# Local attention: projections woven between the first groups, values shared by head pairs, keep-busy products in the later groups' transposes

## The chip, the cores and the metric

The kernel runs on 8 cores of one Trainium2 chip. Two cores share one image of the batch of four; each works out its half of the result. The metric is the time of the slowest core in microseconds: the median of three runs before the change is 593.24 us (591.52 to 594.45).

Names of the engines in the rows: PE is TensorE, PEld its weight load, ACT is ScalarE, DVE is VectorE, POOL is GpSimd, SP is SyncE.

## The reference, cut to what matters

```python
x = x + mamba_gate(_gn(x))          # four scan directions
x = x + full_attention(_gn(x))      # 1024 x 1024 scores
x = x + local_attention(_gn(x))     # LAYER 0 below
x = x + local_attention(_gn(x))     # LAYER 1 below

def local_attention(x):             # 96 channels on a 32 x 32 image
    qkv = x @ qkv_w.T + qkv_b
    for branch, (K, d) in enumerate([(3, 1), (5, 2), (7, 3)]):   # two heads of 16 channels each
        attn = einsum(q * 16 ** -0.5, k at K x K neighbours, dilation d) + rpb
        y[branch] = einsum(softmax(attn), v at the same neighbours)
    return concatenate(y) @ proj_w.T + proj_b
```

`_gn` is a group norm over 32 groups of three channels. Every query pixel sees only the K x K pixels around it, with a step of 1, 2 or 3.

## The kernel before, in words

The change lies in the last hundred microseconds, where the two local layers run, each behind its norm. Layer 0 covers all 32 rows (14 groups of queries), layer 1 the half of the image that the core owns (8 groups).

**Norm.** DVE takes the statistics of the new image (L1662, L1667), PE averages them over the groups (L1353, L1357), ACT works out 1/sqrt (L1575, L1577), and DVE writes the normed image into a padded grid, tile `t_xnp` (L1682). Ahead of layer 1 DVE also selects the core's own half into `t_xf` (L1671).

**Units.** The queries and keys of a layer are projected in units: 13 in layer 0, 10 in layer 1. A unit is one bank of PSUM, filled by PE (`project`, L1427 to L1457) and copied to SBUF by ACT (L1611) or DVE (L1737), turn about; the kinds are `ka`, `qa` (branches 0 and 1) and `kb`, `qb` (branch 2). Unit n waits until unit n-4 is out of its bank. Then PE waits for all units of the layer (`all_units`, L1461).

**Windows.** POOL copies the pixels that a block of queries can see from `t_xnp` into `t_xw` (L1567), 41 windows in layer 0 and 25 in layer 1.

**Groups.** A group is up to four blocks of queries. Its steps, one behind the other: scores on PE (L1473, into bank `t_ps_u` or `t_ps_v`); bias and maximum on DVE (L1748, L1756); exponentials on ACT (L1620, four pairs of an ACTIVATE and the readout of its sum); reciprocal and scaling on DVE (L1763, L1772, tile `t_prn`); transposes on PE (L1500) and the copy of what they give on ACT (L1640, `t_pT`); the weighted sums on PE (L1523). The values of the group's windows are projected by PE (L1488) and copied by ACT (L1631, `t_vk`). In branch 2 of layer 0 (groups 8 to 13), and in groups 4 and 5 of layer 1, a group is one head alone, and the other head's group of the same windows follows it; each projects the values of both heads.

**Order.** It is written out by hand. PE: scores of groups 0 to 2, values of 0, and then for each g: scores of g+3, sums of g-1, transposes of g, values of g+1. ACT and DVE have lists of their own in the same sense. `keep_warm` (L1347) puts products of the identity with itself, whose result nobody reads, into PE's queue; in `group_turned` they stand ahead of the wait for the group's scaled weights. One product is two records in the trace.

Of the kernel before, what the change touches and what calls it, by code (L numbers as in the profile page):

```python
# [14 lines left out]
ALU = mybir.AluOpType  # L15
# [6 lines left out]
L = HW * HW  # L22
# [27 lines left out]
WARM_EACH = 0  # L50
WARM_GROUP = [{0: 8, 1: 4}, {0: 8, 1: 4}]
# [1130 lines left out]
YA_AFTER = [8, 4]  # L1182
GN_STEPS = 6
# [3 lines left out]
def attention(nc, d, kept):  # L1187
    x1, bst, gn, ident, gdev, eps, wqk, wv, side = kept
    with ExitStack() as ctx:
# [57 lines left out]
        unit_bank = [ps_u, ps_v, pT_bank, v_bank]  # L1247
# [70 lines left out]
        def all_units(eng, layer):  # L1318
            total = u0[layer] + len(LAYER_PLANS[layer].units)
            eng.wait_ge(unit_done[0], (total + 1) // 2)  # L1320
            eng.wait_ge(unit_done[1], total // 2)

        def unit_target(layer, n):
            which, first, w, parts = LAYER_PLANS[layer].units[n]
            out = {"qa": qa, "qb": qb, "ka": ka, "kb": kb}[which]
            return out[0:parts, first:first + w], unit_bank[(u0[layer] + n) % 4][0:parts, 0:w], \
                HD ** -0.5 if which[0] == "q" else 1.0
# [15 lines left out]
        def _(pe):  # L1343
# [81 lines left out]
            for layer, plan in enumerate(LAYER_PLANS):  # L1425
# [3 lines left out]
                def project(n):  # L1429
                    which, first, w, parts = plan.units[n]  # L1430
                    at = u0[layer] + n
# [47 lines left out]
                def group_values(g):  # L1479
                    grp, n = groups[g], g0[layer] + g  # L1480
                    nk, _, _ = size(grp)
                    if g:
                        pe.wait_ge(vk_done, n)
                    col = 12 * HP + 2 * grp.branch * HP
                    pe.wait_ge(xw_done, w0[layer] + grp.blocks[-1][2] + 1)
                    for i, (_, _, at) in enumerate(grp.blocks):
                        first = plan.windows[at][0]
                        mm = pe.matmul(v_bank[0:nk, i * 2 * HP:(i + 1) * 2 * HP], xw[:, first:first + nk],  # L1488
                                       wqkv[0:C + 1, layer, col:col + 2 * HP], start=True, stop=True)
                    mm.then_inc(nv_mm, 1)  # L1490

                def group_turned(g):
# [4 lines left out]
                    keep_warm(WARM_GROUP[layer].get(g, WARM_EACH))  # L1497
# [6 lines left out]
                def group_sums(g):  # L1504
# [4 lines left out]
                    pe.wait_ge(vk_done, n + 1)  # L1509
                    step = grp.branch + 1  # L1510
                    for i, ((r0, c0), _, _) in enumerate(grp.blocks):
                        for hd in range(2) if grp.head is None else [grp.head]:
# [4 lines left out]
                            for bank in range(2):  # L1517
                                rr = [r for r in at if (r0 + step * r) // (HW // 2) == bank]
                                if not rr:
# [5 lines left out]
                                    vk[0:nk, n % DEEP, i * 2 * HP + hd * HP:i * 2 * HP + (hd + 1) * HP],  # L1525
# [31 lines left out]
        def _(pool):  # L1557
            pool.memset(xnp[0:C, :], 0.0).then_inc(pad_set, 1)
            pool.memset(xnp[C:C + 1, :], 1.0).then_inc(pad_set, 1)
            for layer, plan in enumerate(LAYER_PLANS):  # L1560
# [3 lines left out]
                if layer:  # L1564
                    pool.wait_ge(nv_mm, g0[layer])
# [5 lines left out]
        def _(act):  # L1571
# [28 lines left out]
            for layer, plan in enumerate(LAYER_PLANS):  # L1600
# [6 lines left out]
                for n in range(len(plan.units)):  # L1607
                    if (u0[layer] + n) % 2 == 0:
                        dst, src, scale = unit_target(layer, n)
                        act.wait_ge(unit_mm, u0[layer] + n + 1)  # L1610
                        nc.scalar.mul(dst, src, scale).then_inc(unit_done[0], 1)  # L1611

# [12 lines left out]
                def values(g):  # L1625
                    grp, n = groups[g], g0[layer] + g
                    nk, nb = size(grp)[0], len(grp.blocks)
                    if n >= DEEP:
                        act.wait_ge(pv_mm, n - DEEP + 1)
                    act.wait_ge(nv_mm, n + 1)  # L1630
                    nc.scalar.copy(vk[0:nk, n % DEEP, 0:nb * 2 * HP], v_bank[0:nk, 0:nb * 2 * HP]).then_inc(vk_done, 1)  # L1631
# [27 lines left out]
        def _(dve):  # L1659
# [4 lines left out]
            def norm(n, src, dst):  # L1664
                base = NORM * n
                dve.wait_ge(gn, base + 2)
                dve.bn_aggr(mv[:, :], bst[:, :, :]).then_inc(gn, 1)  # L1667
                if n == LAYERS:
# [5 lines left out]
                dve.wait_ge(gmean_mm, n + 1)  # L1674
                dve.tensor_copy(gm[:, :], ps_u[0:C, 0:2]).then_inc(gn, 1)

                dve.wait_ge(gn, base + 4)
                dve.scalar_tensor_tensor(cvar[:, :], gm[:, 1:2], gm[:, 1:2], mv[:, 1:2], ALU.mult, ALU.add).then_inc(gn, 1)
# [50 lines left out]
            for layer, plan in enumerate(LAYER_PLANS):  # L1729
# [3 lines left out]
                for n in range(len(plan.units)):  # L1733
                    if (u0[layer] + n) % 2:
                        dst, src, scale = unit_target(layer, n)
                        dve.wait_ge(unit_mm, u0[layer] + n + 1)
                        dve.tensor_scalar(dst, src, scale, None, ALU.mult).then_inc(unit_done[1], 1)  # L1737
                dve.wait_ge(table_in[layer], 16)
# [38 lines left out]
                for g in range(3):  # L1777
                    biased(g)
                    top_of(g)
                    if g == 1:  # L1780
                        inverted(0)
                        scaled(0)
                for g in range(len(groups) - 1):
                    inverted(g + 1)
                    scaled(g + 1)
                    if g + 3 < len(groups):
                        biased(g + 3)
                        top_of(g + 3)
                if plan.cols > HALF:
# [189 lines left out]
```

## Time and profile before

| what | us |
|---|---|
| median of three runs | 593.24 |
| the profiled execution, its own time | 593.07 |
| its span on core 3, the slowest | 591.3 |
| spans of the other cores | 583.9 to 589.5 |
| PE busy on core 3 | 505.8 |
| DVE busy on core 3 | 454.6 |
| POOL busy on core 3 | 325.1 |
| ACT busy on core 3 | 296.6 |

The chain that ended last goes back from the last instruction through the two local layers and is PE almost throughout. The page's shares of busy time are means over the whole span, most of which is the scan; for the local layers the windows and the timeline below are read. A start time is counted from the start of the core's span.

### The profile page before, as it was taken

Reading aid. Unit: us, or ns where it says so; the run is one execution under the profiler, and the core shown is the slowest. Engines: PE = TensorE matmul, PEld = TensorE weight load, DVE = VectorE, ACT = ScalarE, POOL = GpSimd, SP = SyncE. Lnnn points to the kernel's source line nnn. Section 1 sums busy time; section 2 is a strip of 40 time slices with the busy share of each in tenths; the row PEclk is TensorE's granted clock in tenths of the full one; section 3 lists DMA queues with packets and bytes.
Section 4 is the critical chain, followed back from the end, with each engine's and each line's share of the span. In section 5 each row is a group of like instructions: output and inputs, shape, how many; then the busy total and the mean of one; then the engine's idle time right before and its main releaser. Section 6 shows DMA issues by size and latency. Waiting matters only on the chain. (4 is left out here: it accounts for less than half of the span.)

```text
span 591.3 us, 6988 instructions; the slowest of 8 cores (583.9 to 591.3 us)
## 1 busy us (share of the span) xinstructions
PE 505.8 (86%) x2426; PEld 267.5 (45%) x2426; DVE 454.6 (77%) x450; ACT 296.6 (50%) x565; POOL 325.1 (55%) x217
## 2 busy tenths in 40 slices
PE   4895696999997976799979776987999989999996
PEld 3432232323322322355323222542666786986794
DVE  1557799999999989899998999999834435553552
ACT  1558557356364483574576433443114524674274
POOL 3157699868975689889865987770330006000300
PEclk9897699999999999899978999999999998899888
DMA  8327855563574564745864377531115000000000
GB/s 200 81 59 133 191 150 152 145 177 90 157 189 136 136 148 110 177 112 147 182 162 106 93 188 182 144 104 37 40 39 199 1 1 1 3 1 1 3 1 14
DMA packets 22355, 61.99 MB, mean 105 GB/s; under 512 B 7184, under 2 KB 8016, under 8 KB 22064
## 3 DMA queue, kind: packets, MB, share of 16 engines
q1 hardware_dynamic: 21552, 60.36, 39.4%
q0 software_dynamic: 768, 1.18, 1.3%
q8 instruction: 19, 0.31, 0.2%
q14 instruction: 16, 0.13, 0.1%
HBM read 59.50 MB, written 1.25 MB: 103 GB/s over the span
## 5 line engine op out<-in xcount | busy, mean ns | idle before, releaser
L905 POOL TENSOR_TENSOR m_dBx<-m_dtx,m_brep 128x1024 f32<-128x1024 f32 x95 | 226.4, 2394 | 58.3 <-DMA m_brep<-bc 18.2
L488 PE MATMUL m_acc<-m_hst,ident 128*128 128x512 f32 x384 | 188.1, 614 | 1.6 <-DVE m_zs L1012 1.5
L703 ACT ACTIVATE m_dA<-m_dt,m_aneg 128x512 f32<-128x512 f32 x180 | 117.3, 682 | 133.7 <-DVE m_hst L1031 86.7
L1031 DVE TENSOR_TENSOR_SCAN m_hst<-m_dA,m_dBx 128x1024 f32<-128x1024 f32 x60 | 136.9, 2282 | 8.4 <-ACT m_dA L703 5.2
L1007 DVE TENSOR_TENSOR m_hst<-m_hst,m_crep 128x1024 f32<-128x1024 f32 x96 | 114.7, 1195 | 2.6 <-PE m_crep L474 2.6
L474 PE MATMUL m_crep<-m_cpart,m_pick 128*128 128x512 bf16 x192 | 60.1, 396 | 60.6 <-DVE m_hst L1007 55.4
L488 PEld LDWEIGHTS m_acc<-m_hst,ident 128*128 128x128 f32 x384 | 75.2, 197 | 67.1 <-issue 49.5
L1567 POOL COPY t_xw<-t_xnp 97x100 f32<-97x100 f32 (+2 forms) x66 | 15.5, 283 | 101.4 <-DVE t_xnp L1682 101.4
L474 PEld LDWEIGHTS m_crep<-m_cpart,m_pick 128*128 128x128 bf16 x192 | 11.9, 98 | 128.0 <-DVE m_hst L1007 98.4
L1038 DVE TENSOR_TENSOR_SCAN m_hst<-m_dA,m_hst,m_dBx 128x512 f32<-128x512 f32 x30 | 38.5, 1282 | 1.2 <-ACT m_dA L703 0.2
L1034 DVE TENSOR_TENSOR_SCAN m_hst<-m_dA,m_dBx 128x512 f32<-128x512 f32 x30 | 36.4, 1213 | 2.2 <-POOL m_dBx L905 2.2
L1620 ACT ACTIVATE t_pr<-t_sc,t_nmx 128x100 f32<-128x100 f32 (+3 forms) x78 | 28.8, 373 | 5.1 <-DVE t_nmx L1756 5.1
L869 POOL DMA_INDIRECT m_fe<-tok,m_idx x16 | 16.9, 1056 | 18.2 <-DMA tok<-m_dt 14.1
L407 PE MATMUL m_work<-m_seq,m_wconv 97*64 97x512 f32 x96 | 25.9, 618 | 0.0
L1027 DVE TENSOR_TENSOR_SCAN m_hst<-m_dAx,m_dBx 128x1024 f32<-128x1024 f32 x6 | 23.9, 3977 | 0.9 <-POOL m_dBx L905 0.9
L1347 PE MATMUL t_ps_t<-ident 128*128 128x128 f32 x140 | 23.0, 327 | 0.0
L1347 PEld LDWEIGHTS t_ps_t<-ident 128*128 128x128 f32 x140 | 20.9, 234 | 1.7 <-issue 1.5
L911 POOL DMA_INDIRECT m_tmp<-feat,m_inv x8 | 8.1, 1007 | 24.4 <-DMA feat<-m_fe 22.6
L1640 ACT COPY t_pT<-t_ps_t 100x512 f32<-100x512 f32 (+3 forms) x22 | 11.4, 519 | 18.3 <-PE t_ps_t L1500 18.2
L499 PEld LDWEIGHTS m_work<-m_wout,m_zs 128*128 128x128 f32 x84 | 14.5, 190 | 9.3 <-issue 7.4
L1488 PE MATMUL t_ps_t<-t_wqkv,t_xw 97*100 97x64 f32 (+2 forms) x156 | 17.8, 256 | 0.0
L499 PE MATMUL m_work<-m_wout,m_zs 128*128 128x192 f32 x84 | 16.5, 327 | 0.8 <-DVE m_zs L1051 0.8
(276 smaller groups left out, 722.5 us busy)
## 6 DMA issues: line engine op xcount, KB each, us to landing
m_brep<-bc SPq DMA_DIRECT2D x192, 256.0 KB, 4.3
t_table<-in_table SPq DMA_DIRECT2D x1, 1526.0 KB, 7.8
m_cw<-in_convw SPq DMA_DIRECT2D x2, 672.0 KB, 7.1
t_table<-in_table SPq DMA_DIRECT2D x1, 1045.5 KB, 10.1
m_cres<-m_bcs SPq DMA_DIRECT2D x6, 128.0 KB, 2.6
m_hst<-in_w_in SPq DMA_DIRECT2D x1, 672.0 KB, 5.8
m_wout<-in_wout SPq DMA_DIRECT2D x1, 576.0 KB, 10.4
m_brep<-in_inv_flip SPq DMA_DIRECT2D x1, 512.0 KB, 3.7
```

Source lines behind the costliest of these rows:

```text
L407: mm = pe.matmul(dst[LO * i:LO * i + LO], wconv[:, i, n, LO * j:LO * j + LO], seq[:, 2 * t + i, n + HALF * h:n + HALF * (h + 1)], start=n ...
L474: mm = pe.matmul(half(crep, h), pick[:, s, :, :].rearrange("p i m -> p (i m)"), half(cpart[:, t, :], h), start=True, stop=True)
L488: mm = pe.matmul(half(acc, h), ident[:, :], half(hst[:, g % H_RING, :], h), start=s == 0, stop=s == NS - 1)
L499: mm = pe.matmul(out[:, q * 2 * C:(q + 1) * 2 * C], y[:, j, bass.ts(2 * n + q, P)], wout[:, t, j, :], start=j == tiles[0], stop=j == tiles ...
L703: nc.scalar.activation(dA_half(q), half(dt[:, i % DT_RING, :], h), ACT.Exp, scale=aneg[:, t, j, s:s + 1]).then_inc(dA_done, 1)
L905: pool.tensor_tensor(dBx[:, g % B_RING, :], dtx[:, i % DTX_RING, :], brep[:, g % R_RING, :], ALU.mult).then_inc(dBx_done, 1)
L1007: dve.tensor_tensor(h, h, crep[:, :], ALU.mult).then_inc(hC_done, 1)
L1031: dve.tensor_tensor_scan(out, dA[:, a:a + L], inp, 0.0, ALU.mult, ALU.add).then_inc(scan_done, 1)
L1034: dve.tensor_tensor_scan(half(out, 0), dA_half(FIRST[g]), half(inp, 0), 0.0, ALU.mult, ALU.add).then_inc(scan_mid, 1)
L1038: dve.tensor_tensor_scan(half(out, 1), dA_half(FIRST[g] + 1), half(inp, 1), out[:, HALF - 1:HALF], ALU.mult, ALU.add).then_inc(scan_done, 1)
L1347: pe.matmul(bank[:, 0:P], ident[:, :], ident[:, :], start=True, stop=True)
L1620: e = nc.scalar.activation(pr[0:rows, n % DEEP, i * nk:(i + 1) * nk], sc[0:rows, n % DEEP, i * nk:(i + 1) * nk], ACT.Exp, bias=nmx[0:rows, ...
```

## The change

Five edits, all in the local layers:

1. `EARLY = 5`: PE projects five units ahead of the first scores; the others follow one at a time between the steps of the first groups (`late`), and ACT and DVE copy them out between their own steps (`unit`). The wait for all units is replaced by one for the units that a group reads. Units from the fifth on use the two halves of one other bank of PSUM, and a unit from n = 6 on waits for unit n-2. Scores of group 2 stand behind the values of group 0.
2. The second head's group of a pair neither projects nor copies values: it reads the first one's. That takes out three sets in layer 0 (groups 9, 11 and 13) and one in layer 1 (group 5).
3. `WARM_GROUP`: the keep-busy products were 8 in group 0 and 4 in group 1 of either layer. Now layer 0 has 2 in each of groups 7 to 13, layer 1 has 4 in group 0 and 2 in each of the others.
4. In the norm ahead of layer 1, `t_xf` is worked out behind the two small steps that lead to the variance instead of ahead of them.
5. POOL starts layer 1's windows once the values and units of layer 0 are projected.

```diff
+WARM_GROUP = [{g: 2 for g in range(7, 14)}, {g: 4 if g == 0 else 2 for g in range(8)}]
+EARLY = 5
...
-                    if n >= 4:
-                        unit_evacuated(pe, layer, n - 4)
-                    bank = unit_bank[at % 4]
+                    if n >= 6:
+                        unit_evacuated(pe, layer, n - 2)
+                    bank = unit_bank(n)
...
-                for n in range(len(plan.units)):
+                def late(k):
+                    if EARLY + k < len(plan.units):
+                        project(EARLY + k)
+
+                for n in range(EARLY):
                     project(n)
-                all_units(pe, layer)
...
+                    units_upto(pe, layer, max(last_unit(layer, g), 3))       # in group_scores
...
                 def group_values(g):
+                    if grp.head == 1:
+                        return
...
-                for g in range(3):
-                    group_scores(g)
+                group_scores(0)
+                group_scores(1)
+                late(0)
                 group_values(0)
+                late(1)
+                group_scores(2)
+                late(2)
...
+                    late(3 + g)                                              # in the loop over groups
...
                 weights(0)
                 weights(1)
+                unit(EARLY)
                 values(0)
+                unit(EARLY + 1)
                 for g in range(len(groups)):
                     if g + 2 < len(groups):
                         weights(g + 2)
+                    if g == 0:
+                        unit(EARLY + 2)
                     turned(g)
                     if g + 1 < len(groups):
                         values(g + 1)
+                    unit(EARLY + 3 + g)
```

How that stands in PE's queue. The opening of layer 0 before: behind the units (L1456) come scores (L1473), values (L1488), products (L1347) and the first transposes (L1500).

```order
L1456 MATMUL t_ps_u<-t_xnp,t_wqkv 64x363
L1456 MATMUL t_ps_v<-t_xnp,t_wqkv 64x363
L1456 MATMUL t_ps_t<-t_xw,t_wqkv 64x363 x2
L1456 MATMUL t_ps_u<-t_xw,t_wqkv 64x363
L1473 MATMUL t_ps_u<-t_ka,t_qa 64x100 x8
L1473 MATMUL t_ps_v<-t_ka,t_qa 64x100 x8
L1473 MATMUL t_ps_u<-t_ka,t_qa 64x100 x8
L1488 MATMUL t_ps_t<-t_wqkv,t_xw 100x64 x4
L1473 MATMUL t_ps_v<-t_ka,t_qa 64x100 x8
L1347 MATMUL t_ps_t<-ident 128x128 x8
L1500 MATMUL t_ps_t<-ident,t_prn 100x128 x4
L1488 MATMUL t_ps_t<-t_wqkv,t_xw 100x64 x4
```

The same place now; units are L1458, L1464 and L1475, scores L1496, values L1513, transposes L1525:

```order
L1458 MATMUL t_ps_s<-t_xnp,t_wqkv 64x256
L1464 MATMUL t_ps_s<-t_xnp,t_wqkv 64x128 x2
L1496 MATMUL t_ps_u<-t_ka,t_qa 64x100 x8
L1496 MATMUL t_ps_v<-t_ka,t_qa 64x100 x8
L1458 MATMUL t_ps_s<-t_xnp,t_wqkv 64x256
L1464 MATMUL t_ps_s<-t_xnp,t_wqkv 64x128 x2
L1513 MATMUL t_ps_t<-t_wqkv,t_xw 100x64 x4
L1458 MATMUL t_ps_s<-t_xnp,t_wqkv 64x256
L1464 MATMUL t_ps_s<-t_xnp,t_wqkv 64x128 x2
L1496 MATMUL t_ps_u<-t_ka,t_qa 64x100 x8
L1475 MATMUL t_ps_s<-t_xnp,t_wqkv 64x363
L1496 MATMUL t_ps_v<-t_ka,t_qa 64x100 x8
```

The first scores now stand behind the fifth unit (its rows are the first two here); three more units, two of queries (L1458 with L1464) and one of keys (L1475), lie between the steps that follow, and the last scores step here, that of group 3, is followed at once by the first transposes, with no product between.

A later stretch of layer 0's queue before, where the groups of single heads begin (sums are L1523):

```order
L1500 MATMUL t_ps_t<-ident,t_prn 100x128 x4
L1488 MATMUL t_ps_t<-t_wqkv,t_xw 121x64 x3
L1473 MATMUL t_ps_v<-t_kb,t_qb 121x121 x3
L1523 MATMUL t_ps_s<-t_pT,t_vk 32x8x8 x8
L1500 MATMUL t_ps_t<-ident,t_prn 121x121 x3
L1488 MATMUL t_ps_t<-t_wqkv,t_xw 121x64 x3
```

The same place now (products are L1367, sums L1551):

```order
L1367 MATMUL t_ps_t<-ident 128x128 x2
L1525 MATMUL t_ps_t<-ident,t_prn 100x128 x4
L1513 MATMUL t_ps_t<-t_wqkv,t_xw 121x64 x3
L1496 MATMUL t_ps_v<-t_kb,t_qb 121x121 x3
L1551 MATMUL t_ps_s<-t_pT,t_vk 32x8x8 x8
L1367 MATMUL t_ps_t<-ident 128x128 x2
L1525 MATMUL t_ps_t<-ident,t_prn 121x121 x3
L1496 MATMUL t_ps_u<-t_kb,t_qb 121x121 x3
```

Two products now stand ahead of each transposes step, and the second head's group has no values step (nothing between the transposes of 121 rows and the next scores).

The opening of layer 1's queue before:

```order
L1456 MATMUL t_ps_t<-t_xnp,t_wqkv 64x297 x2
L1456 MATMUL t_ps_u<-t_xw,t_wqkv 64x198
L1456 MATMUL t_ps_v<-t_xw,t_wqkv 64x198
L1456 MATMUL t_ps_t<-t_xw,t_wqkv 64x198
L1473 MATMUL t_ps_u<-t_ka,t_qa 64x100 x8
L1473 MATMUL t_ps_v<-t_ka,t_qa 64x100 x8
L1473 MATMUL t_ps_u<-t_ka,t_qa 64x100 x8
L1488 MATMUL t_ps_t<-t_wqkv,t_xw 100x64 x4
L1473 MATMUL t_ps_v<-t_ka,t_qa 64x100 x8
L1347 MATMUL t_ps_t<-ident 128x128 x8
L1500 MATMUL t_ps_t<-ident,t_prn 100x128 x4
```

The same place now:

```order
L1464 MATMUL t_ps_t<-t_xnp,t_wqkv 64x128 x2
L1475 MATMUL t_ps_s<-t_xnp,t_wqkv 64x297
L1496 MATMUL t_ps_u<-t_ka,t_qa 64x100 x8
L1496 MATMUL t_ps_v<-t_ka,t_qa 64x100 x8
L1475 MATMUL t_ps_s<-t_xnp,t_wqkv 64x297
L1513 MATMUL t_ps_t<-t_wqkv,t_xw 100x64 x4
L1475 MATMUL t_ps_s<-t_xnp,t_wqkv 64x297
L1496 MATMUL t_ps_u<-t_ka,t_qa 64x100 x8
L1475 MATMUL t_ps_s<-t_xw,t_wqkv 64x198
L1496 MATMUL t_ps_v<-t_ka,t_qa 64x100 x8
L1367 MATMUL t_ps_t<-ident 128x128 x4
L1525 MATMUL t_ps_t<-ident,t_prn 100x128 x4
```

Two units of keys and one of queries now stand among the first scores and values; the products ahead of the first transposes are four instead of eight.

## Rows read from the trace of the kernel before

**Rows 1.** spans, one row per core: us from first to last instruction, mean granted TensorE clock.

```profile
core 3: 591.3 us, clock 0.954
...
core 7: 589.5 us, clock 0.956
```

**Rows 2.** windows of core 3: stretch, length, busy us (instructions) per engine, clock, DMA.

```profile
505.00:518.50 13.50, 13.50 (x196) 12.20 (x194) 7.02 (x16) 10.22 (x41) 0.00 (x0) 0.97 0.01 2
518.50:538.00 19.50, 19.50 (x191) 15.95 (x189) 10.48 (x26) 14.86 (x59) 0.00 (x0) 1.00 0.01 2
...
577.40:591.30 13.90, 8.79 (x99) 6.01 (x98) 2.88 (x7) 6.04 (x23) 0.00 (x0) 0.87 0.05 15
```

**Rows 3.** windows of core 1, two stretches of layer 0.

```profile
497.00:520.00 23.00, 23.00 (x303) 20.49 (x302) 14.47 (x33) 18.60 (x79) 0.00 (x0) 1.00 0.01 2
520.00:537.00 17.00, 17.00 (x90) 13.02 (x89) 5.77 (x14) 7.51 (x30) 0.00 (x0) 0.50 0.00 1
```

**Rows 4.** timeline of core 3, opening of layer 0: start, duration, instruction, idle before.

```profile
486.56 0.81 DVE L1682 TENSOR_SCALAR t_xnp<-t_x,t_gm,t_grstd 96x1024 f32<-96x1024 f32 x1 [1.21 <-ACT t_grstd L1577]
487.52 9.64 POOL L1567 COPY t_xw<-t_xnp 97x121 f32<-97x121 f32 x41 [44.95 <-DVE t_xnp L1682]
...
490.42 0.42 DVE L1737 TENSOR_SCALAR t_qa<-t_ps_t 128x256 f32<-128x256 f32 x1 [0.73 <-PE t_ps_t L1445]
...
495.48 0.47 ACT L1611 ACTIVATE t_qb<-t_ps_u 64x363 f32<-64x363 f32 x1 [0.76 <-PE t_ps_u L1456]
...
496.00 0.92 PE L1473 MATMUL t_ps_u<-t_ka,t_qa 32*64 32x100 f32 x16 [0.56 <-ACT t_qb L1611]
...
500.04 0.57 DVE L1772 TENSOR_TENSOR t_prn<-t_pr,t_recs 128x400 f32<-128x400 f32 x1
...
501.15 0.35 ACT L1631 COPY t_vk<-t_ps_t 100x256 f32<-100x256 f32 x1
...
501.17 3.78 PE L1347 MATMUL t_ps_t<-ident 128*128 128x128 f32 x16
...
504.75 1.06 PE L1500 MATMUL t_ps_t<-ident,t_prn 128*100 128x128 f32 x4
```

**Rows 5.** timeline of core 1, the same opening.

```profile
481.50 0.81 DVE L1682 TENSOR_SCALAR t_xnp<-t_x,t_gm,t_grstd 96x1024 f32<-96x1024 f32 x1 [1.21 <-ACT t_grstd L1577]
...
495.13 2.05 PE L1347 MATMUL t_ps_t<-ident 128*128 128x128 f32 x16
...
497.01 0.60 PE L1500 MATMUL t_ps_t<-ident,t_prn 128*100 128x128 f32 x4
```

**Rows 6.** chain that ended last, core 3: start, us, piece.

```profile
492.38 0.61 PE t_ps_u L1456 x2
...
508.06 1.09 PE t_ps_t L1347 x8
...
529.78 0.59 PE t_ps_t L1488 x6
```

**Rows 7.** timeline of core 3, norm ahead of layer 1.

```profile
549.76 1.28 DVE L1671 SCALAR_TENSOR_TENSOR t_xf<-t_x,side,t_xa 96x1024 f32<-96x1024 f32 x1 [0.25 <-ACT t_xa L1605]
...
551.25 0.22 DVE L1678 SCALAR_TENSOR_TENSOR t_cvar<-t_gm,t_mv 96x1 f32<-96x1 f32 x1
...
552.67 0.81 DVE L1682 TENSOR_SCALAR t_xnp<-t_xf,t_gm,t_grstd 96x1024 f32<-96x1024 f32 x1 [1.21 <-ACT t_grstd L1577]
```

**Rows 8.** timeline of core 3, opening of layer 1.

```profile
556.32 0.38 ACT L1611 ACTIVATE t_qa<-t_ps_u 128x256 f32<-128x256 f32 x1 [0.72 <-PE t_ps_u L1445]
...
558.23 0.50 PE L1456 MATMUL t_ps_t<-t_xw,t_wqkv 97*64 97x198 f32 x2
...
559.14 0.91 PE L1473 MATMUL t_ps_u<-t_ka,t_qa 32*64 32x100 f32 x16 [0.42 <-ACT t_qb L1611]
...
563.55 3.58 PE L1347 MATMUL t_ps_t<-ident 128*128 128x128 f32 x16
...
566.92 0.75 PE L1500 MATMUL t_ps_t<-ident,t_prn 128*100 128x128 f32 x4
```

More of the change, by code:

```diff
@@ L1182 @@
 YA_AFTER = [8, 4]
+VALUE_SETS = [(layer, g) for layer, p in enumerate(LAYER_PLANS) for g, grp in enumerate(p.groups) if grp.head != 1]
 GN_STEPS = 6
@@ L1316, in unit_evacuated, with units_upto, last_unit, value_set @@
             eng.wait_ge(unit_done[at % 2], at // 2 + 1)
-        def all_units(eng, layer):
-            total = u0[layer] + len(LAYER_PLANS[layer].units)
+        def units_upto(eng, layer, n):
+            total = u0[layer] + n + 1
             eng.wait_ge(unit_done[0], (total + 1) // 2)
             eng.wait_ge(unit_done[1], total // 2)
+        def last_unit(layer, g):
+            plan = LAYER_PLANS[layer]
+            grp, kinds = plan.groups[g], [u[0] for u in plan.units]
+            if grp.branch < 2:
+                return kinds.index("qa") + grp.qcol // (4 * NQ2)
+            return kinds.index("qb") + grp.qcol // (3 * plan.q3)
+        def value_set(layer, g):
+            return VALUE_SETS.index((layer, g - 1 if LAYER_PLANS[layer].groups[g].head == 1 else g))
+        def last_reader(v):
+            layer, g = VALUE_SETS[v]
+            return g0[layer] + g + (1 if LAYER_PLANS[layer].groups[g].head == 0 else 0)
         def unit_target(layer, n):
@@ L1325, in unit_target @@
             out = {"qa": qa, "qb": qb, "ka": ka, "kb": kb}[which]
-            return out[0:parts, first:first + w], unit_bank[(u0[layer] + n) % 4][0:parts, 0:w], \
+            return out[0:parts, first:first + w], unit_bank(n)[0:parts, 0:w], \
                 HD ** -0.5 if which[0] == "q" else 1.0
@@ L1508, in group_sums @@
                     pe.wait_ge(npT_done, n + 1)
-                    pe.wait_ge(vk_done, n + 1)
+                    v = value_set(layer, g)
+                    pe.wait_ge(vk_done, v + 1)
+                    if grp.branch == 2:
+                        units_upto(pe, layer, len(plan.units) - 1)
                     step = grp.branch + 1
@@ L1606, in _, with unit @@
                 norm(1 + layer)
-                for n in range(len(plan.units)):
-                    if (u0[layer] + n) % 2 == 0:
+                def unit(n):
+                    if n < len(plan.units) and (u0[layer] + n) % 2 == 0:
                         dst, src, scale = unit_target(layer, n)
@@ L1611, in _ @@
                         nc.scalar.mul(dst, src, scale).then_inc(unit_done[0], 1)
+                for n in range(EARLY):
+                    unit(n)
                 def weights(g):
@@ L1625, in values @@
                 def values(g):
-                    grp, n = groups[g], g0[layer] + g
+                    grp = groups[g]
+                    if grp.head == 1:
+                        return
+                    v = value_set(layer, g)
                     nk, nb = size(grp)[0], len(grp.blocks)
[L1628 to L1631, printed above, removed]
+                    if v >= DEEP:
+                        act.wait_ge(pv_mm, last_reader(v - DEEP) + 1)
+                    act.wait_ge(nv_mm, v + 1)
+                    nc.scalar.copy(vk[0:nk, v % DEEP, 0:nb * 2 * HP], v_bank[0:nk, 0:nb * 2 * HP]).then_inc(vk_done, 1)
                 def turned(g):
@@ L1732, in _, with unit @@
                 norm(1 + layer, img, xnp_grid[0:C, 0:HW, 0:HW])
-                for n in range(len(plan.units)):
-                    if (u0[layer] + n) % 2:
+                def unit(n):
+                    if n < len(plan.units) and (u0[layer] + n) % 2:
                         dst, src, scale = unit_target(layer, n)
@@ L1737, in _ @@
                         dve.tensor_scalar(dst, src, scale, None, ALU.mult).then_inc(unit_done[1], 1)
+                for n in range(EARLY):
+                    unit(n)
                 dve.wait_ge(table_in[layer], 16)
@@ L1775, in scaled @@
                                       ALU.mult).then_inc(prn_done, 1)
-                for g in range(3):
+                for g in range(2):
                     biased(g)
                     top_of(g)
-                    if g == 1:
-                        inverted(0)
-                        scaled(0)
+                unit(EARLY)
+                unit(EARLY + 1)
+                inverted(0)
+                scaled(0)
+                biased(2)
+                top_of(2)
+                unit(EARLY + 2)
                 for g in range(len(groups) - 1):
@@ L1788, in _ @@
                         top_of(g + 3)
+                    unit(EARLY + 3 + g)
                 if plan.cols > HALF:
```

26 lines of the change are left out of this document (13 added, 13 removed).

## The prediction

> **What bounds the kernel now.** I read the cores first: core 3 ends last, at 591.3 us, and core 7 at 589.5 [rows 1]. The execution took 593.07 us, so 1.8 lie around the span; the median of the runs is 593.24, 0.2 more. I work on core 3 and count every gain in full until the other cores would take over.
>
> Then the windows: from 505 to 538 us PE is busy in every microsecond of both stretches, while ACT has 10.22 of 13.50 and DVE 7.02 [rows 2]. In the groups of layer 0 time is PE's time, and an instruction added to its queue costs its length. From 577 to the end PE is busy for 8.79 of 13.90 us [rows 2]: there a chain from engine to engine sets the pace, and some PE work has room.
>
> Then the granted clock. Core 1 runs 23 us at 1.00 and then 17.00 at 0.50, with PE busy throughout both stretches [rows 3]; 0.50 is 1.2 GHz, 1.00 is 2.4. Core 3 has 1.00 in that later stretch [rows 2] but half clock in the opening: its 16 product records take 3.78 us, core 1's 2.05 [rows 4, 5].
>
> Last the timeline of the openings, for the waits. On core 3 the norm ends at 486.56 + 0.81 = 487.37. The first scores start at 496.00, behind the last unit's copy (495.48 + 0.47); the first transposes start at 504.75, where the products end, although the weights were ready at 500.04 + 0.57 = 500.61 [rows 4].
>
> **The change part by part.**
>
> *Layer 0, opening.* Scores 0 now need units 0 to 3, the last of them out at 490.42 + 0.42 = 490.84 [rows 4]. PE has a fifth unit to do by then, as before, so I put them at 490.95, 5.05 us earlier. What is late next: scores 3 stand ahead of transposes 0 in the queue and read the query unit that ACT copies out only behind the exponentials of groups 0 and 1 and the first values copy. Before, that values copy ended at 501.15 + 0.35 = 501.50, 5.50 after the first scores [rows 4]; a query unit's copy adds 0.38 [rows 8], so scores 3 start at 490.95 + 5.50 + 0.4 = 496.9 and, with the 0.92 of a scores step, transposes 0 at about 498.0. By then weights 0 have long been ready (4.6 us after scores 0). Before, 504.75: **-6.7**. At equal clock the step is smaller: core 1, at full clock, went from its norm's end (481.50 + 0.81 = 482.31) to transposes 0 (497.01) in 14.7 us [rows 5], the new order takes 498.0 - 487.4 = 10.6, so 4.1 are order and products and 2.6 are clock. The 2.6 come only if core 3's opening now runs at full clock, as core 1's did in the old order [rows 5]. The new one has one wait of PE, for scores 3, where the old one had several, for copies, weights and products' turn; I take full clock.
>
> *Late units.* Of the eight, three lie ahead of transposes 0 in waits; five follow, where PE is full: 5 x 0.61 [rows 6] = **+3.05**. Their copies go to ACT and DVE, which have room (3.3 and 6.5 us in the first window of [rows 2], for three and two copies of under 0.5).
>
> *Products of group 1.* They go from a full PE: **-1.1** [rows 6].
>
> *Shared values.* Three sets of 0.59 [rows 6] in layer 0; the third stands beside ACT's chain at the layer's end, so two count: **-1.2**. The ACT copies that go with them (0.35 each) were hidden; bounds 0 and -1.0.
>
> *Products of the later groups.* A product at full clock is 2.05 / 8 = 0.26 [rows 5], at half 3.78 / 8 = 0.47 [rows 4]. Fourteen in a full PE: **+3.5** (up to 6.6 at half clock, and down to 2.5 where the last two groups wait for ACT).
>
> Layer 0: -6.7 + 3.05 - 1.1 - 1.2 + 3.5 = -2.5.
>
> *Norm.* The selection into `t_xf` takes 1.28 us and stood ahead of the small steps; behind them it would start at 551.25 + 0.22 = 551.47 and end at 552.75, and the norm's last step, which waits for it, started at 552.67 [rows 7]. On core 3, where products at half clock hold the mean back, that is +0.1; where the products run at full clock they end up to 3.58 - 2.05 = 1.5 us sooner [rows 5, 8] and the mean with them, of which I estimate half as a gain, -0.8. I take **0**, bounds -0.8 and +0.1.
>
> *Layer 1, opening.* Scores 0 need unit 3, out at 556.32 + 0.38 = 556.70, against 559.14 before [rows 8]. Then unit 5, a key unit, is copied by ACT behind two groups' exponentials (5.15 us after the scores, from the values copy in [rows 4]) at about 562.3, unit 7 waits for its bank, scores 3 stand behind unit 7 in the queue, then four products: at full clock 0.34 + 0.95 + 1.0, transposes 0 at 564.6; at half clock twice that, 566.9. Before, 566.92 [rows 8]. PE has several such waits in a row here, more than in layer 0, and before it had half clock in this place with fewer of them (3.58 for 16 records [rows 8]). So I expect half clock for most of it and take **-0.8**.
>
> *Layer 1, the rest.* Two units behind transposes 0, 0.50 a pair of records that overlap [rows 8], some 0.35 each: +0.7. Products: two fewer in group 1, twelve more in groups 2 to 7: 10 x 0.26 = +2.6, of which about 1.0 falls into PE's waits of the last groups. One set of values: -0.6. Together **+1.8** (bounds +0.7 and +4.5, the latter at half clock).
>
> *POOL's wait in layer 1* is over long before the norm ends; its copies start with the norm in both versions: 0.
>
> A rule that speaks against the opening: POOL's 41 window copies run from 487.52 for 9.64 us, and DVE's first scaling, 500.04 before, was behind them [rows 4]; now it falls beside them. The Trainium skill, "SBUF — State Buffer", "Who interferes with whom", says that a DVE instruction with two SBUF inputs contends with a GpSimd instruction that reads SBUF, and that one of the two then blocks fully. No row before shows these two side by side. A copy takes 9.64 / 41 = 0.24 us; two scalings delayed by one copy each would come out of slack of some two us ahead of transposes 0, so the sum is the same by either.
>
> Sum: -2.5 + 0 - 0.8 + 1.8 = -1.5, so 593.07 - 1.5 = **591.6 us**.
>
> **The rivals.**
>
> *All openings at full clock.* The products of group 0 in layer 1 and the denser end of layer 0 keep the clock at 1.00 there too. For it: core 1 had it in layer 0's opening with a wait of the same kind [rows 5]. Against: core 3 lost it in both openings [rows 4, 8]. Then layer 1's transposes come another 1.5 us earlier (3.58 - 2.05) and the norm gives 0.8: 589.3.
>
> *The slow clock moves to the later groups (the other side).* Core 1, whose opening ran at full clock, then had 17 us at half clock in the groups of single heads; core 3, whose opening was slow, did not [rows 3, 2]. If a full-clock opening is what leads there, core 3 gets it now. Over those 17 us core 1 got through 90 matmul records where core 3 in the 19.50 us from 518.50 did 191 [rows 3, 2]; at core 3's rate the 90 are 9.2 us, so it costs about 7.8 us (the two stretches do not hold quite the same steps; instructions twice as long would make it 8.5 at most): 591.6 + 7.8 = 599.4. It decides as soon as it lasts for more than 10 us on the last core. Against it: two products a group now stand in exactly this stretch. But PE was busy for 23.00 of 23 us before the clock fell [rows 3], so a fuller queue need not prevent it.
>
> *The weaving costs its place.* PE waits in each of the first five groups for a bank or a unit that ACT copies late, 0.4 us each, and layer 1 for two such waits of a whole exponentials step (some 2 us): the order's gain of 4.1 falls to 2 and layer 1's 0.8 is gone: 594.4. Against: ACT's room of 3.3 us in those groups.
>
> **How the numbers follow.** Forecast 0.47, with its own range of 590.3 to 594; full clock throughout 0.32; slow later groups 0.11; weaving that costs 0.10. A measurement of this kernel tells no less than about 0.5% from no change, 590.3 to 596.2 around the median. Faster: nearly all of the second case and some of the first, 0.37. Slower: the third and the tails of the first and fourth, 0.15. Same: 0.48. The range leaves out the third case and a little on the low side: 588.2 to 596.5.
>
> **What would show it.** Right, step by step: the first scores of layer 0 about 3.6 us behind the norm's end and transposes 0 about 10.6 behind it; five units of 0.6 between the groups' steps; no values step in groups 9, 11 and 13; product pairs of 0.5 in groups 7 to 13 and the clock at 1.00 there on all cores; in layer 1 transposes 0 at 11 to 13.5 us behind the norm, with a stretch below 1.00. Wrong: a stretch of 0.50 in the later groups of the last core, or a wait of PE for ACT's unit copies in groups 1 to 5, or no stretch below 1.00 in either opening.

## The result, and the profile after

The changed kernel takes 603.59 us (median of five runs, 602.17 to 605.73), the kernel before 593.24. The ratio is 1.019, 95% interval 1.014 to 1.024: slower by 1.4 to 2.4%, where 591.6 and a range of 588.2 to 596.5 were forecast. The profiled execution took 603.27 us. Executions in which one die took over 1% longer than the other at a lower clock stay out of every ratio (the profiled one too; a second profiled one, below, counts and shows the same); where too few others were left for an interval, an experiment is judged by its trace.

The cores' spans and mean clocks in it, the rows that answer to [rows 1]:

```profile
core 0: 601.5 us, clock 0.936
core 1: 595.0 us, clock 0.951
...
core 3: 600.6 us, clock 0.937
...
core 6: 585.4 us, clock 0.969
core 7: 598.6 us, clock 0.938
```

Cores 0, 3 and 7 have a mean clock of about 0.94 and are late; core 6 has 0.969 and ended 16 us before core 0. A span also holds the scan ahead, whose end differs by execution and core: layer 0's norm ended between 479.9 and 491.2 us here, between 478.2 and 487.4 before. So I compare from the norm's end, by core, in what follows: the *local part* is the time from the end of layer 0's norm to the end of the span.

Layer 0 first, the timeline of core 3, as in [rows 4]:

```profile
482.97 0.81 DVE L1727 TENSOR_SCALAR t_xnp<-t_x,t_gm,t_grstd 96x1024 f32<-96x1024 f32 x1 [1.21 <-ACT t_grstd L1611]
...
487.40 0.91 PE L1496 MATMUL t_ps_u<-t_ka,t_qa 32*64 32x100 f32 x16
...
492.79 0.37 ACT L1645 ACTIVATE t_qa<-t_ps_s 128x256 f32<-128x256 f32 x1
...
493.22 0.90 PE L1496 MATMUL t_ps_v<-t_ka,t_qa 32*64 32x100 f32 x16 [0.44 <-ACT t_qa L1645]
...
494.05 0.64 PE L1525 MATMUL t_ps_t<-ident,t_prn 128*100 128x128 f32 x4
```

The norm ends at 483.78, the first scores start 3.62 us later, scores 3 (493.22) behind ACT's copy of their query unit, as worked out, and transposes 0 at 494.05, 10.3 us behind the norm against 17.4 before. The clock was 1.00 throughout layer 0 on all eight cores. From the norm to the start of the copy of layer 0's last sums, core 3 took 54.5 us; before it was 57.2. On the five cores that had 17 us of half clock in this layer before, as core 1 in [rows 3], it went from 61 to 54.5.

Three pieces of the chain there (start, us, piece), which answer to [rows 6]:

```profile
495.37 0.76 PE t_ps_s L1475 x2
...
518.01 0.64 PE t_ps_t L1367 x4
518.65 0.44 PE t_ps_t L1525 x4
```

A unit between the groups' steps costs 0.76 and not the 0.61 it has among other units. A pair of products takes 0.64, and the transposes behind it become shorter (0.44; before the pairs begin, such a step of four is a piece of 0.57).

Now layer 1. Windows of core 3 from the first scores on (columns as in [rows 2]):

```profile
549.40:555.90 6.50, 5.20 (x64) 3.57 (x64) 5.20 (x12) 3.87 (x21) 2.88 (x14) 1.00 0.02 5
555.90:570.00 14.10, 14.10 (x89) 11.82 (x90) 4.08 (x11) 6.00 (x27) 0.00 (x0) 0.50 0.00 1
570.00:590.00 20.00, 19.53 (x145) 17.66 (x145) 5.06 (x14) 7.09 (x29) 0.00 (x0) 0.50 0.00 1
```

In the opening PE is busy for only 5.20 of 6.50 us, at 1.00; then the clock is 0.50, and PE is full or nearly so. It stayed there for 37.5 us, on core 4 for 24, on cores 5 and 6 for 7; on cores 0 and 7 it lasted to the end of the span (45 and 49 us in the record of the clock, which runs 2 us past the last instruction). The same windows on core 1:

```profile
549.00:556.00 7.00, 7.00 (x42) 7.00 (x43) 3.76 (x7) 1.61 (x3) 0.00 (x0) 0.62 0.00 0
559.40:566.00 6.60, 5.31 (x64) 3.70 (x66) 5.32 (x12) 3.97 (x21) 2.77 (x13) 1.00 0.02 5
566.00:580.00 14.00, 14.00 (x164) 12.04 (x164) 6.79 (x18) 8.81 (x36) 0.00 (x0) 1.00 0.01 1
```

Core 1 was at half clock in the norm ahead, from 547.5 to 554.3 (the first row's 0.62 is a mean), and went through the same opening and the groups behind it at 1.00. From the first scores to the copy of the last sums, layer 1's groups took 30.4 us on core 1 and 45.9 on core 3; before they took 25.3 at full clock and 27.0 on core 3. The 15.5 us between these two cores are clock, and they are more than the loss: core 3's local part grew from 103.9 to 116.8 us, while core 1's went from 105.7 to 103.8.

Where the opening's gap comes from, on core 3's timeline:

```profile
549.48 0.91 PE L1496 MATMUL t_ps_u<-t_ka,t_qa 32*64 32x100 f32 x16
...
554.60 0.36 ACT L1657 ACTIVATE t_pr<-t_sc,t_nmx 128x100 f32<-128x100 f32 x1
...
554.96 0.39 ACT L1645 ACTIVATE t_kb<-t_ps_s 64x297 f32<-64x297 f32 x1
...
555.41 0.55 PE L1475 MATMUL t_ps_s<-t_xw,t_wqkv 97*64 97x198 f32 x2 [1.24 <-ACT t_kb L1645]
...
555.89 1.57 PE L1496 MATMUL t_ps_v<-t_ka,t_qa 32*64 32x100 f32 x16
...
557.39 2.08 PE L1367 MATMUL t_ps_t<-ident 128*128 128x128 f32 x8
...
559.26 1.06 PE L1525 MATMUL t_ps_t<-ident,t_prn 128*100 128x128 f32 x4
```

PE stands for 1.24 us before a query unit (L1475 at 555.41), whose half bank ACT empties at 554.96, behind the exponentials of groups 0 and 1. The scores behind it start at 555.89 and already take 1.57 us for 16 records, where those at 549.48 took 0.91: the clock has fallen.

### The profile page after: what moved, and what is told of

It is laid out like the page before. It is cut to its first block and busy times, and to the rows that moved or that the text cites. A ratio compares the mean times of both kernels' runs of the same rounds, so it can differ in the third digit from the quotient of the medians.

```text
span 601.5 us, 6963 instructions; the slowest of 8 cores (585.4 to 601.5 us)
## 1 busy us (share of the span) xinstructions
PE 512.8 (85%) x2402; PEld 272.4 (45%) x2418; DVE 454.3 (76%) x450; ACT 295.3 (49%) x561; POOL 325.9 (54%) x217
## 5 line engine op out<-in xcount | busy, mean ns | idle before, releaser
L474 PE MATMUL m_crep<-m_cpart,m_pick 128*128 128x512 bf16 x176 | 55.8, 392 | 62.0 <-DVE m_hst L1007 51.1
L1657 ACT ACTIVATE t_pr<-t_sc,t_nmx 128x100 f32<-128x100 f32 (+3 forms) x78 | 28.8, 372 | 4.7 <-DVE t_nmx L1804 4.5
L1680 ACT COPY t_pT<-t_ps_t 100x512 f32<-100x512 f32 (+3 forms) x22 | 11.4, 519 | 33.4 <-PE t_ps_t L1525 33.4
L1367 PE MATMUL t_ps_t<-ident 128*128 128x128 f32 x156 | 27.0, 319 | 0.0
L1367 PEld LDWEIGHTS t_ps_t<-ident 128*128 128x128 f32 x156 | 22.1, 215 | 2.6 <-issue 1.9
L911 POOL DMA_INDIRECT m_tmp<-feat,m_inv x8 | 8.0, 998 | 24.7 <-DMA feat<-m_fe 22.5
L1551 PE MATMUL t_ps_s<-t_pT,t_vk 100*32 100x64 f32 (+8 forms) x300 | 17.4, 249 | 2.3 <-ACT t_pT L1680 2.3
L1513 PE MATMUL t_ps_t<-t_wqkv,t_xw 97*100 97x64 f32 (+2 forms) x132 | 17.9, 289 | 0.0
## 6 DMA issues: line engine op xcount, KB each, us to landing
t_table<-in_table SPq DMA_DIRECT2D x1, 1526.0 KB, 10.5
```

The costliest lines, as they stand in the source:

```text
L474: mm = pe.matmul(half(crep, h), pick[:, s, :, :].rearrange("p i m -> p (i m)"), half(cpart[:, t, :], h), start=True, stop=True)
L1367: pe.matmul(bank[:, 0:P], ident[:, :], ident[:, :], start=True, stop=True)
L1551: mm = pe.matmul(img[:, first:first + step * (len(rr) - 1) + 1:step, c0:c0 + step * (n_cols - 1) + 1:step], vk[0:nk, v % DEEP, i * 2 * HP ...
L1657: e = nc.scalar.activation(pr[0:rows, n % DEEP, i * nk:(i + 1) * nk], sc[0:rows, n % DEEP, i * nk:(i + 1) * nk], ACT.Exp, bias=nmx[0:rows, ...
```

## The experiments

Two questions: what makes the clock fall in layer 1's opening, and what keeps it down. The theories named in the expectations:

- A: the clock falls in any case, and the run of eight products in group 0 used to end it.
- B: PE's waits between the woven units make it fall and keep it down. E is B with one wait named, the 1.24 us above.
- C: the pairs of products in the later groups keep it down.
- D: the pairs hold the clock where PE would lose it (in layer 0), and are not needed in layer 1 where its opening is unwoven.
- F: the order of small steps in the woven opening makes it fall, waits or not.

"Groups" is again the time from a layer's first scores to the copy of its last sums. Behind these, at the very end of every kernel, the clock falls too, with little PE work left; that is not counted.

**Layer 1's products as before.**

```diff
-WARM_GROUP = [..., {g: 4 if g == 0 else 2 for g in range(8)}]
+WARM_GROUP = [..., {0: 8, 1: 4}]
```

> The changed kernel with layer 1's keep-busy products as they were before (8 in group 0, 4 in group 1, none later); weaving, sharing and layer 0's products stay. Changed kernel 603.6 us. Theory A (the clock falls at layer 1's opening in any case, and what brought it back within 3.4 us before was the run of eight products in group 0): half clock in layer 1 for at most 7 us on every core, about 591 us. Theory B (the waits of PE between the woven units cause the fall and keep it): stretches of 20 us and more remain, 600 us or more. Theory C (the pairs of products in the later groups keep the clock down): short stretches, about 591 us, as A.

Measured: the clock fell in the opening on all eight cores, for 3.4 to 6.8 us, and on seven of them a second time some 20 us later, for 6.8 us and once for 17; groups 30.4 to 35.6 us, local part 101.2 to 107.4 against 103.7 to 118.6. Its fastest execution took 592.0 us, the profiled one 599.4. Windows of core 0, and two rows of its timeline:

```profile
557.40:564.00 6.60, 5.31 (x65) 3.64 (x66) 5.26 (x12) 3.96 (x22) 2.95 (x14) 1.00 0.01 2
564.00:571.00 7.00, 7.00 (x44) 6.74 (x44) 1.39 (x3) 1.94 (x9) 0.00 (x0) 0.51 0.01 2
571.00:584.00 13.00, 12.53 (x157) 10.25 (x156) 6.94 (x19) 8.90 (x38) 0.00 (x0) 1.00 0.01 1
584.00:591.00 7.00, 7.00 (x43) 4.98 (x41) 0.65 (x2) 2.56 (x9) 0.00 (x0) 0.53 0.00 0
```

```profile
565.45 3.78 PE L1367 MATMUL t_ps_t<-ident 128*128 128x128 f32 x16
...
571.09 0.55 PE L1475 MATMUL t_ps_s<-t_xw,t_wqkv 97*64 97x198 f32 x2
```

The same gap (PE busy 5.31 of 6.60), the same fall, but here sixteen records of products in one piece lie in the slow stretch, and the next unit (0.55) runs at full clock. So the run of eight ends the stretch; without the later pairs the clock falls again from 584.5. A is right on the recovery, and B's second half is not borne out: the waits are the same here, and the first stretch is short. C falls with the kernel without any products:

**No products in layer 1.**

```diff
+WARM_GROUP = [..., {}]
```

> The changed kernel with no keep-busy products in layer 1's groups; all else stays. Theory A: nothing brings the clock back, the long half-clock stretches remain; 18 products fewer, at half clock 0.5 us each on PE's path, take off up to 9 us of a long stretch: 595 to 600 us. Theory B: the same, 595 to 600 us. Theory C: short stretches only, about 589 us.

Measured: half clock for 27 to 41 us on seven cores; groups 36.8 to 38.7 us there, local part up to 110.4. Windows of core 0:

```profile
546.40:552.80 6.40, 5.16 (x64) 3.55 (x64) 5.16 (x12) 3.85 (x20) 2.79 (x13) 1.00 0.02 5
552.80:585.00 32.20, 30.75 (x229) 24.41 (x228) 9.13 (x24) 14.36 (x58) 0.00 (x0) 0.50 0.00 1
```

A PE that is nearly full (30.75 of 32.20) does not by itself come back, and it isn't the pairs that keep it down.

**Layer 1 unwoven, new products.**

```diff
-EARLY = 5
+EARLY = [5, 10]        # by layer
```

> The changed kernel with all ten units of layer 1 projected ahead of its first scores; layer 0 woven, sharing and the new products in both layers stay. Theory A: the fall stays and lasts, with only four products in group 0: 600 us or more on the last core. Theory B: no long stretch of half clock, about 592 us. Theory C: as A, 600 us or more.

Measured: no half clock in layer 1's groups on any core, groups 26.7 us on all, local part 100.0 to 102.6; the ratio to the kernel before is 0.997 (0.991 to 1.003). A and C had expected 600 us and more. Windows of core 3:

```profile
545.10:551.00 5.90, 5.64 (x35) 3.23 (x34) 2.21 (x6) 1.57 (x4) 5.70 (x25) 1.00 0.01 3
551.00:577.00 26.00, 24.64 (x305) 21.19 (x304) 13.11 (x33) 17.06 (x73) 0.18 (x1) 1.00 0.01 2
```

**The kernel before with layer 1's new products.**

> The kernel before with layer 1's products in the new layout (4 in group 0, 2 in each later group); nothing else changed. Kernel before 593.2 us. Theory A: the fall at layer 1's opening, 3.4 us long before on core 3, now lasts for 15 us and more on some cores: 600 us or more. Theory B: the stretch stays short, only the products cost: about 595 us. Theory C: as A, 600 us or more.

Measured: groups 26.7 us on the three cores at full clock (25.3 before), and 28.1 to 29.5 on the five with a fall of 3.4 or 6.8 us in the opening. The 1.4 us between 25.3 and 26.7 hold ten products more behind the first transposes and four fewer ahead of them; from the first transposes on, the cores at full clock took 2.3 us more, where the prediction put 2.6 less about 1.0. Windows of core 1:

```profile
553.30:561.20 7.90, 7.44 (x91) 5.64 (x88) 4.61 (x11) 3.90 (x17) 3.58 (x17) 1.00 0.00 1
561.20:564.60 3.40, 3.40 (x20) 3.36 (x19) 3.26 (x8) 2.89 (x14) 0.00 (x0) 0.50 0.02 5
564.60:584.00 19.40, 18.88 (x220) 15.93 (x219) 6.85 (x19) 11.84 (x47) 0.00 (x0) 1.00 0.00 1
```

So A's first half is wrong: with an unwoven opening the clock does not fall in any case, and where it fell, four products were enough to get out in 3.4 to 6.8 us. The long stretches need the weave, which is B's first half. The two kernels that follow keep the weave and take the wait alone.

**The wait filled with six products**, and **the unit copied early**, with the woven order kept:

```diff
                 group_scores(2)
+                if layer:
+                    keep_warm(6)
                 late(2)
```

> The changed kernel with six more keep-busy products in layer 1, put where PE waits 1.24 us for the bank of the unit that ACT copies behind two groups' exponentials. Theory E (that wait lets the clock fall, at full clock the six take about 1.5 us): no half clock in the opening, layer 1's groups 30 to 31 us from their first scores, as on the two cores of the changed kernel that did not fall. The rival F (the order of small steps in the woven opening makes the fall, waits or not): the fall stays, and the products at half clock add 3 us: 35 us or more.

```diff
                 weights(0)
+                if layer:
+                    unit(EARLY)
                 weights(1)
-                unit(EARLY)
+                if not layer:
+                    unit(EARLY)
```

> The changed kernel with layer 1's sixth unit copied by ACT ahead of group 1's exponentials instead of behind them, so that PE gets its bank about 1.8 us earlier; products and the rest as changed. Theory E: PE's wait of 1.24 us is gone, no half clock in the opening, layer 1's groups about 29 us from their first scores. Rival F: the fall stays, 33 to 47 us.

Measured: with the wait filled, layer 1's groups took 30.6 us on all eight cores, with the unit copied early 29.1 on all eight, no stretch of half clock in them on any. Windows of core 3 with the wait filled:

```profile
548.90:556.90 8.00, 7.95 (x93) 6.13 (x94) 5.75 (x13) 5.27 (x27) 2.85 (x14) 1.00 0.02 4
556.90:579.00 22.10, 21.06 (x236) 17.48 (x234) 8.49 (x23) 12.54 (x48) 0.00 (x0) 1.00 0.01 1
```

Three rows of core 3's timeline with the unit copied early: ACT's copy, the weight load of the query unit, which waits for it for 0.15 us, and its products on PE, whose row shows no wait where the changed kernel's had 1.24 us:

```profile
550.94 0.40 ACT L1645 ACTIVATE t_kb<-t_ps_s 64x297 f32<-64x297 f32 x1
...
551.51 0.19 PEld L1475 LDWEIGHTS t_ps_s<-t_xw,t_wqkv 97*64 97x64 f32 x2 [0.15 <-ACT t_kb L1645]
...
551.52 0.55 PE L1475 MATMUL t_ps_s<-t_xw,t_wqkv 97*64 97x198 f32 x2
```

F falls: the order of PE's steps is the same, and filling the gap or removing it does the same to the clock. The filled one, whose six products cost 1.5 us (30.6 against 29.1), had the time of the kernel before (ratio 1.001, 0.998 to 1.005). The other was run again, with the changed kernel beside it:

> The changed kernel with layer 1's sixth unit copied ahead of group 1's exponentials, once more and against the kernel before. Theory E: no half clock in layer 1's opening on any core in the profiled execution, layer 1's groups 29.1 us; from the norm of layer 0 to the end 100 to 101 us where the kernel before took 103.7 to 108.5, so 3 to 5 us faster than before, 588 to 590 us. Rival F: the single look was luck; some executions fall and last 33 us and more in layer 1, and the median is no better than before, 593 us or more.

> The changed kernel itself, beside the two kernels above and on the same chip. Theory E: again long stretches of half clock from layer 1's opening on (7 to 49 us) on the cores that did not fall in the norm ahead of it, none in layer 0, and a time of 600 to 606 us. The rival (the first measurement was made under another load): 595 us or less.

Measured: 588.36 us against 592.59 for the kernel before and 602.29 for the changed one on the same chip. The ratio to before is 0.993 (0.990 to 0.997): a little faster than the kernel before, by 0.7%, and faster than the changed one. With the unit copied early, layer 1's groups took 29.1 us on all eight cores, the local part 99.8 to 102.4; the changed kernel's groups took again 30.4 to 46.8, with stretches of 3.4 to 48.5 us. Windows of core 3 of the kernel with the unit copied early, from the first scores on:

```profile
549.97:555.10 5.13, 5.09 (x62) 3.56 (x62) 3.92 (x9) 2.51 (x14) 2.85 (x14) 1.00 0.01 3
555.10:579.00 23.90, 22.81 (x265) 18.97 (x264) 10.24 (x27) 15.27 (x63) 0.00 (x0) 1.00 0.01 1
```

Three profiled executions hold the changed layer 1 with its wait: two of the changed kernel, and the next experiment's. The clock fell in the opening on 19 of their 24 cores, and on none of 24 in the three with the wait filled or removed. So the wait makes it fall here, though not every time.

In some executions of these kernels one core still ended 8 to 12 us late with a mean clock of about 0.95 (597.1 us at worst with the unit copied early). Only the profiled execution has a trace, so where those lost their clock is open.

**What holds the clock elsewhere.** Layer 0 without its fourteen products:

> The changed kernel with no keep-busy products in layer 0's groups (layer 1 as changed). What is tested is the term of +3.5 us for layer 0's fourteen products and what it buys: theory D (the pairs hold the clock in the groups of single heads) expects a stretch of half clock of about 17 us there, some 37 us behind the norm, on the cores whose opening ran at full clock, and layer 0's groups 3 to 4 us longer than the changed kernel's 50.87 us. The rival (the new opening alone removed that stretch) expects full clock there and about 47.4 us.

Measured: on four cores a stretch of 10.2 to 13.6 us of half clock from 36 to 39 us behind the norm on, layer 0's groups 51.8 to 52.9 us; on the other four none, 47.65. Windows of core 6:

```profile
495.00:523.10 28.10, 28.10 (x329) 22.09 (x328) 16.43 (x39) 20.98 (x85) 0.00 (x0) 1.00 0.01 2
523.10:533.30 10.20, 10.20 (x47) 6.92 (x45) 4.06 (x10) 4.89 (x19) 0.00 (x0) 0.50 0.00 0
533.30:540.00 6.70, 5.27 (x64) 4.38 (x63) 0.15 (x1) 1.87 (x5) 0.00 (x0) 0.99 0.01 2
```

PE was busy in all of the 28.10 us ahead of the fall, so a wait is not needed for one. The products cost 50.87 - 47.65 = 3.2 us and remove a stretch that costs 4.1 to 5.2 where it comes: with them no core lost the clock in layer 0's groups in any of ten profiled executions. D is right in kind; its stretch of about 17 us was too long, and four cores did as its rival said. In layer 1, the products as before behind an unwoven opening:

> The changed kernel with layer 1's units all ahead of the first scores and layer 1's products as before (8 in group 0, 4 in group 1); sharing, layer 0 and the norm as changed. With all of layer 1 unwoven and with the new products, the groups of layer 1 took 26.7 us, of which ten products more are some 1.4 to 2.5 us. Theory D (the pairs are not needed in layer 1 where the opening is unwoven): 25 us or less at full clock, or 26.5 with a fall of 3.4 us at the opening as before; from the norm of layer 0 to the end 98.5 to 100.5 us. The rival (the pairs are what kept the unwoven opening from falling): stretches of 10 us and more, 103 us or more.

Measured: groups 24.7 us on three cores, 26.3 to 27.8 on five, which fell in the later groups; local part 98.0 to 103.8, ratio 0.994 (0.989 to 0.998). D holds there on three cores and misses on five; its rival, that the opening falls without the pairs, misses on all eight. And the kernel with the unit copied early, but without the pairs of groups 4 to 7:

> The same kernel, and layer 1's groups 4 to 7 without their pairs of products (8 products fewer). If nothing needs them: layer 1's groups 1 to 2 us shorter, 27.1 to 28.1 us, at full clock, and the run 1 to 2 us faster. If they hold the clock: a stretch of half clock begins in layer 1's later groups on some cores, and the run is 2 us and more slower.

Measured: the clock fell 87.5 to 89.0 us behind the norm on seven cores; groups 27.2 us on the eighth, 28.8 to 30.9 on these; ratio 0.997 (0.994 to 1.000), so nothing of the 1.9 us of products saved is left. Windows of core 5:

```profile
551.00:572.80 21.80, 21.28 (x258) 17.26 (x257) 13.50 (x33) 14.66 (x67) 2.94 (x14) 1.00 0.01 3
572.80:590.00 17.20, 10.58 (x59) 6.38 (x56) 1.39 (x3) 3.69 (x11) 0.00 (x0) 0.50 0.04 11
```

Both say the same: in the later groups, too, the products buy about what they cost.

**Sharing alone.**

> The kernel before with only the sharing of values by head pairs. By the prediction's terms (two sets of 0.59 on PE's path in layer 0, one of 0.6 in layer 1): layer 0's groups 1.2 us shorter than before on cores in the same clock pattern (47.4 against 48.59, or 51.2 against 52.4), layer 1's 0.6 shorter (26.4 against 26.97, or 24.8 against 25.34). The rival (ACT's copies were on the path too): up to 1.0 us more.

Measured: in layer 0, 44.2 us on the core that ran it at full clock, against 45.4 on two cores of the kernel before with new products in layer 1, whose layer 0 is unchanged; and 47.4 on the core that fell in the opening as core 3 did before, against 48.6. Both give -1.2, as its two sets on the path say; the rival's further gain did not come. Layer 1 shows no gain: 30.9 to 31.2 us, because the clock fell in its opening for 6.8 us and again later. Windows of core 3:

```profile
543.00:551.50 8.50, 8.04 (x84) 5.84 (x83) 4.18 (x9) 2.75 (x10) 5.78 (x25) 1.00 0.01 3
551.50:558.30 6.80, 6.80 (x44) 6.42 (x42) 4.39 (x11) 4.00 (x21) 0.00 (x0) 0.50 0.00 1
558.30:571.80 13.50, 13.03 (x169) 11.26 (x167) 6.28 (x17) 10.07 (x42) 0.00 (x0) 1.00 0.01 2
```

Layer 1's opening is the same code as before, and there three cores were at half clock for 3.4 us, one for 6.8 and four not at all. So the code of the opening does not decide alone; what else does, no run here tells.

## Why the prediction was wrong, step by step

**Layer 0: right in its sum, in part by luck.** Sum -2.5, measured 54.5 - 57.2 = -2.7. The opening gave 7.1 where 6.7 was said, with the first scores at 3.6 and transposes 0 at 10.3 (10.6). Five units cost 0.76 each, 3.8 in place of 3.05: two records between other steps do not overlap as units in a row do. The products cost 3.2 (3.5), sharing gave 1.2 (1.2). These misses, -0.4, +0.75 and -0.3, cancel. Full clock in the opening, assumed, came.

**Norm: better than said.** The time from layer 0's last copy to the norm's end went from 8.89 to 8.03 us on core 3; 0 was taken, with a bound of -0.8. On cores 1 and 2, whose norm fell to half clock, it was 10.5.

**Layer 1: the step that failed.** It is the term "Layer 1, the rest", +1.8 with +4.5 as its bound at half clock. The opening ahead of it came about as said: PE's wait was seen, in its place and with its cause, and so was the fall, and transposes 0 started 12.97 us behind the norm on core 3, where 11 to 13.5 was said (-0.5 in place of -0.8). But from there to the copy of the last sums core 3 took 36.1 us where it had taken 19.2: +16.9. On core 1, which did not fall there, it was 22.0: +2.9. The other 14 us are clock.

Two things led there. The fall was priced by the kernel before, 1.5 us for sixteen records in group 0, and the rest was added up as if the clock would come back there, as it had. And the bound of +4.5 is about what the added work alone takes at half clock (0.7 + 2.6 - 1.0 = 2.3, and twice that); the work that was there already runs at half clock too. Why the clock did not come back is known in part: behind the woven opening, four products or none left it down for up to 49 us, and the old run of eight ended it within 6.8; behind an unwoven one four were enough. What sets the length, from 3.4 to 49 us with the same code, stays open.

For all of layer 1 from its norm on, core 3 took 49.1 us where it had taken 32.6, +16.5 in place of the +1.0 of both terms together. Core 1 took 33.7, 1.1 more than core 3 before and 2.7 more than a core at full clock before.

**The rivals.** The slower one had the right kind and sign, but stood in the wrong place: it put the slow stretch into layer 0's groups of single heads, where the products kept it away (on all eight cores, in both profiled executions). For layer 1 no rival asked what would end the stretch. It priced such a stretch at 7.8 us for 17; layer 1 paid 15.5 for 37.5. Full clock in all openings came true in layer 0 on eight cores and in layer 1 on two. The weaving that costs its place had waits of PE in layer 1, and one came; but at full clock that wait is worth 1.3 us (30.4 against 29.1), and its price through the clock stood nowhere.

**The rule on shared ports.** POOL's copies in layer 0's opening, all 41 in one row, and from the timeline DVE's first scaling, both on core 3:

```profile
L1601 POOL COPY t_xw<-t_xnp x41: 273/281/642, 483.9 to 493.7; 97x100 f32<-97x100 f32 x32, 97x121 f32<-97x121 f32 x9
```

```profile
491.43 0.58 DVE L1820 TENSOR_TENSOR t_prn<-t_pr,t_recs 128x400 f32<-128x400 f32 x1
```

The copies took 273, 281 and 642 ns (shortest, median, longest), and the 41 of them 10.00 us in place of 9.64 [rows 4]. The long one started at 491.51, just behind the scaling's start, and ended at 492.15, just behind its end. So it is on all eight cores: one copy of 0.62 to 0.65 us, begun some 0.1 us behind the first scaling's start, where no copy before took more than 0.36. The scaling took 0.57 to 0.61 us, held up neither by that copy nor by one begun 0.1 us ahead of it. The Trainium skill, "SBUF — State Buffer", "Who interferes with whom", says that a DVE instruction with two SBUF inputs contends with a GpSimd instruction that reads SBUF, and that the lock on the ports they share is exclusive. The trace agrees, with POOL as the one that waits. The sum counted nothing for it, and that held: the longest wait for a window was 0.2 us on PE's weight load.

## What to carry to other kernels

Before you weave work into an opening, look up whose copy each woven step waits for: one copy behind two groups' exponentials made PE stand for 1.24 us, and that cost 15.5 us on core 3 through the clock, while copying it one step earlier made the whole change a gain of 0.7%. Keep-busy products held the clock here in a wait and also in layer 0's groups, where PE was full; when you move them, ask what used to bring the clock back at the place that they leave. A price for a slow stretch is read together with what ended it, and it covers all the work that falls into the stretch, not only what you add.

## What I had not expected of the hardware

- Half clock can last while PE is busy all the time: 14.10 of 14.10 and 19.53 of 20.00 us at 0.50 on core 3 of the changed kernel. A gap of 1.24 us stood ahead of it.
- The clock can also fall while PE is busy all the time: 28.10 of 28.10 us ahead of the fall in layer 0 without its products (core 6). With two products a group there, 3.2 us in all, it did not fall.
- The same layer 1's stretches lasted between 3.4 and 49 us, and differed by when they began, counted from layer 1's norm. PE's wait lies from 7.9 to 9.1 us. On nine cores of the three profiled executions the clock fell within it, at 8.4 to 8.8 us, and stayed down for 6.8 us; on nine it fell behind it, at 9.2 to 11.4, and stayed down for 17 to 49. One more core, whose norm had a short stretch, fell at 10.3 for 3.4 us.
- A core that was at half clock for 6.8 us in the norm ahead did not fall in the opening (cores 1 and 2 here, 0 and 4 in the second execution), though PE stood there as long: 5.31 of 6.60 us busy. One core with no such stretch ahead did not fall either (core 1 of the kernel without layer 0's products, after the same 1.24 us). Why, no run tells.
